# Last cross-attention: the closing norm of two groups moved from VectorE to ScalarE and GpSimd

### What does this kernel compute?

```python
def _L3_xattn_ref(x, context, Wq, Wkv, null_kv, Wout, ln_scale, ln_bias):
    ...
    q = q * scale
    sim = jnp.einsum('bhid,bhjd->bhij', q, k)          # 16 heads, 64 keys and a null key
    attn = jax.nn.softmax(sim, axis=-1)
    out = jnp.einsum('bhij,bhjd->bhid', attn, v)
    out = out.transpose(0, 2, 1, 3).reshape(b, -1, INNER)
    out = jnp.einsum('bnf,fd->bnd', out, Wout)
    mu = jnp.mean(out, axis=-1, keepdims=True)
    var = jnp.var(out, axis=-1, keepdims=True)
    return (out - mu) * jax.lax.rsqrt(var + EPS) * ln_scale + ln_bias

x = x + jnp.tanh(g_xattn[3]) * _L3_xattn_ref(_layernorm(x, axis=-1), ctx_2048, ...)
x = x + jnp.tanh(g_ffn[3]) * _L3_ffn_ref(_layernorm(x, axis=-1), ...)
```

### Which lines change?

For groups 0 and 1 the closing norm leaves VectorE. ScalarE computes `(out - mean) * rstd` in place in four iterations (7, 8, 11, 12), GpSimd scales it by ln_scale and adds it to X (`add_group`, after its division of tiles 9 and 13). Group 2 stays on VectorE in iterations 14 and 15, group 3 behind the loop. The next stage's statistics of group 0 are taken in iterations 10 and 11 and those of group 1 in iteration 14; ScalarE normalises these groups for the next stage in iterations 13 to 15. GpSimd also takes over the product of ln_scale and the gate.

```diff
@@ interleave, group
+    def interleave(self, other, own_places, other_places):
+
+        self.order, other.order = own_places, other_places
+        other.groups_before = self.groups_before
...
-        return self.groups_before + self.stride * g
+        return self.groups_before + (self.stride * g if self.order is None else self.order[g])
@@ -2664,6 +2669,9 @@
     KV_BANK, FOLD_BANKS = (4, 7, 4, 6, 6), ((1, 2), (1, 2), (1, 2), (7, 6), (7, 6))
     KEYS_COPIED = 2 * FIRST + 16
 
+    OWN_AT = {7: (0, 1), 8: (2, 3), 11: (4, 5), 12: (6, 7)}
+    FOLLOWING_AT = {14: (2, 3), 15: (4, 5, 6, 7)}
+
     def __init__(self, c):
         self.c, self.all_added = c, NG
         sc, d = c.scratch(), c.d
@@ -2925,8 +2933,9 @@
     def pool(self, g):
         c, s = self.c, self.s
         self.norm.pool(g)
-        shift = self.affine[:, 1, :]
+        scale, shift = self.affine[:, 0, :], self.affine[:, 1, :]
         c.pool_chain.link(g, g.tensor_scalar(shift, shift, c.gates[:, 3:4], None, ALU.mult))
+        self.scale_ready = c.pool_chain.step(g.tensor_scalar(scale, scale, c.gates[:, 3:4], None, ALU.mult))
         self.norm.wait_normed(g, NT)
         for j in range(NT):
             g.wait_ge(s["summed"], 2 * (j + 1))
@@ -2938,13 +2947,38 @@
             if j % 2 and j < 2 * NG:
                 tiles = c.X[:, GROUP * (j // 2):GROUP * (j // 2) + GROUP, :]
                 c.pool_chain.link(g, g.tensor_tensor(tiles, tiles, bc(shift[:, None, :], (P, GROUP, D)), ALU.add))
-            if j % GROUP == 2 and j > GROUP:
-                self.post.pool_group(g, j // GROUP - 1)
-            if j % GROUP == 1 and j > 2 * GROUP:
-                self.following_pool(g, j // GROUP - 2)
+            q = j // GROUP
+            if j in (6, 10):
+                self.post.negate_means(g, q - 1)
+                self.post.pool_group(g, q - 1)
+                self.post.offset_group(g, q - 1)
+            elif j in (9, 13):
+                self.add_group(g, q - 2)
+            elif j == 12:
+                self.following_pool(g, 0)
+            elif j == 14:
+                self.post.pool_group(g, q - 1)
+        self.following_pool(g, 1)
         self.following_pool(g, NG - 2)
         self.post.pool_group(g, NG - 1)
         self.following_pool(g, NG - 1)
+
+    def add_group(self, g, q):
+
+        c, s, tiles = self.c, self.s, slice(GROUP * q, GROUP * q + GROUP)
+        rows, sums = c.XN[:, tiles, :], c.X[:, tiles, :]
+        g.wait_ge(s["out_copied"], GROUP * q + 9)
+        c.pool_chain.link(g, g.tensor_tensor(rows, rows, bc(self.affine[:, 0:1, :], (P, GROUP, D)), ALU.mult))
+        g.tensor_tensor(sums, sums, rows, ALU.add).then_inc(s["added"], 1)
+
+    def normalize_own(self, a, tiles):
+
+        c, post, q = self.c, self.post, tiles[0] // GROUP
+        a.wait_ge(c.rstd_done, 2 * (post.group(q) + 1))
+        a.wait_ge(c.pool_chain.sem, post.offsets[q])
+        for j in tiles:
+            a.activation(c.XN[:, j, :], c.XN[:, j, :], ACT.Identity, bias=c.offset[:, j:j + 1],
+                         scale=c.rstd[:, j:j + 1])
 
     def following_pool(self, g, q):
 
@@ -3058,9 +3092,13 @@
             copy_turned(j)
             if j + 2 < NT:
                 exponentials(j + 2)
+            if j in self.OWN_AT:
+                self.normalize_own(a, self.OWN_AT[j])
+            if j in self.FOLLOWING_AT:
+                self.next.norm.normalize_act(a, self.FOLLOWING_AT[j])
             copy_result(j)
-            if j >= 9:
-                self.next.norm.normalize_act(a, (j - 9,))
+            if j == 13:
+                self.next.norm.normalize_act(a, (0, 1))
 
     def dve(self, v):
         c, s, own, bank = self.c, self.s, self.own, self.c.bank
@@ -3112,9 +3150,6 @@
                 negate_nulls(1)
             if j + 1 < NT:
                 sums(j + 1)
-            if j == 0:
-                own.link(v, v.tensor_scalar(self.affine[:, 0, :], self.affine[:, 0, :], c.gates[:, 3:4], None,
-                                            ALU.mult))
             self.norms_between(v, j)
         last = range(NT - 2, NT)
         self.post.tile_stats(v, last, s["out_copied"])
@@ -3126,25 +3161,26 @@
 
         c, s, scale, following = self.c, self.s, self.affine[:, 0, :], self.next.norm
         q, step = j // GROUP - 1, j % GROUP
-        if step == 0 and q >= 1:
-            following.tile_stats(v, range(GROUP * q - 2, GROUP * q))
         if q < 0:
             return
         first, second = range(GROUP * q, GROUP * q + 2), range(GROUP * q + 2, GROUP * q + GROUP)
-        if step == 0:
-            self.post.tile_stats(v, first, s["out_copied"])
-        elif step == 1:
-            self.post.tile_stats(v, second, s["out_copied"])
-        elif step == 2:
+        if step < 2:
+            self.post.tile_stats(v, second if step else first, s["out_copied"])
+        elif j in (10, 11):
+            v.wait_ge(s["added"], 1)
+            following.tile_stats(v, (0, 1) if j == 10 else (2, 3))
+        elif j == NT - 2:
+            v.wait_ge(s["added"], 2)
+            following.tile_stats(v, (4, 5, 6, 7))
+            v.wait_ge(c.pool_chain.sem, self.scale_ready)
             self.half_added = c.dve_chain.step(self.post.add_tiles(v, q, first, scale, c.X))
-        else:
+        elif j == NT - 1:
             self.post.add_tiles(v, q, second, scale, c.X).then_inc(s["added"], 1)
             v.wait_ge(c.dve_chain.sem, self.half_added)
             following.tile_stats(v, first)
             v.wait_ge(s["added"], q + 1)
-            if q == NG - 2:
-                following.tile_stats(v, second)
-                self.post.tile_stats(v, range(GROUP * (NG - 1), GROUP * (NG - 1) + 2), s["out_copied"])
+            following.tile_stats(v, second)
+            self.post.tile_stats(v, range(GROUP * (NG - 1), GROUP * (NG - 1) + 2), s["out_copied"])
 
 
 class DispatchStage:
@@ -3326,7 +3362,6 @@
     def act(self, a):
         c, s, turn = self.c, self.s, self.norm.turn
         turn.act_group(a, 0)
-        self.norm.normalize_act(a, range(NT - 9, NT - 8))
         turn.act_group(a, 1)
         self.norm.normalize_act(a, range(NT - 8, NT - GROUP))
         turn.act_group(a, NG - 2)
@@ -3464,7 +3499,7 @@
             if kind is MaskedStage:
                 stages[-2].ln2.alternate(stages[-1].norm)
             if kind is DispatchStage:
-                stages[-2].post.alternate(stages[-1].norm)
+                stages[-2].post.interleave(stages[-1].norm, (0, 1, 3, 6), (2, 4, 5, 7))
         block = ctx.enter_context(nc.Block())
 
         dispatch = [st for st in stages if isinstance(st, DispatchStage)]
```

More of the change, by code:

```diff
@@ L129, in __init__ @@
         self.at = self.normed = 0
-        self.by_half = False
+        self.by_half, self.order = False, None
         self.offsets = {}
```

### Where does the old version spend its time?

One profiled execution on the slowest core, in us unless ns is written; L12 is line 12 of the kernel. 1 busy time (PEld: TensorE's weight loads), 2 busy tenths in 40 slices (PEclk: granted clock), 3 DMA queues, 4 the chain that ended last, 5 costly groups with the idle time before them and its releaser, 6 DMA issues. The chain is left out here.

```text
span 929.3 us, 14695 instructions
## 1 busy us (share of the span) xinstructions
PE 761.3 (82%) x4955; PEld 519.0 (56%) x4955; DVE 629.1 (68%) x1757; ACT 408.2 (44%) x896; POOL 374.9 (40%) x537
## 2 busy tenths in 40 slices
PE   3576999936898989897899699889999989886473
PEld 1555888814444445443535676557754457665363
DVE  4765322247788887773799976888967778994421
ACT  2034444403666666676244065435530047664310
POOL 6154334167655554500485333221101036543363
PEclk9967999976999999999999989999999989987697
DMA  7604776610000000000000000000010050001320
GB/s 195 266 26 133 205 218 201 206 38 9 15 14 13 12 7 2 1 1 1 1 0 1 1 1 1 1 1 1 1 69 0 22 160 2 23 24 45 91 55 28
DMA packets 52635, 48.59 MB, mean 52 GB/s; under 512 B 6900, under 2 KB 47751, under 8 KB 52306
## 3 DMA queue, kind: packets, MB, share of 16 engines
q1 hardware_dynamic: 49010, 40.06, 14.3%
q0 software_dynamic: 3552, 7.61, 3.0%
HBM read 38.47 MB, written 9.37 MB: 51 GB/s over the span
## 5 line engine op out<-in xcount | busy, mean ns | idle before, releaser
L1738 DVE TENSOR_REDUCE scratch<-psum 128x2 f32<-128x512 f32 (+1 forms) x160 | 106.6, 684 | 36.4 <-PE psum L1445 22.1
L1656 ACT ACTIVATE scratch<-psum 128x512 f32<-128x512 f32 x160 | 94.4, 603 | 67.3 <-PE psum L1465 67.3
L237 POOL TENSOR_SCALAR veps<-moments 128x4 f32<-128x4 f32 (+1 forms) x52 | 10.6, 205 | 239.9 <-DVE moments L158 238.2
L318 ACT ACTIVATE XT<-psum 128x512 f32<-128x512 f32 (+1 forms) x40 | 22.2, 561 | 119.6 <-PE psum L303 119.5
L941 DVE SCALAR_TENSOR_TENSOR scratch<-psum,b_block_bias,scratch 128x256 f32<-128x256 f32 (+1 forms) x48 | 18.6, 429 | 70.9 <-ACT scratch L1103 65.8
L1013 POOL DMA_INDIRECT scratch<-pair_rows,b_gather_at x39 | 39.2, 1005 | 65.2 <-PE psum L1157 42.3
L2616 PE MATMUL psum<-late,scratch 128*128 128x512 f32 x128 | 55.3, 592 | 0.0
L1465 PE MATMUL psum<-scratch,arena 128*128 128x256 bf16 x256 | 49.6, 276 | 5.4 <-ACT scratch L1636 4.4
L303 PE MATMUL psum<-ident,XN 128*128 128x128 f32 x144 | 27.8, 322 | 30.9 <-DVE XN L169 25.6
L1445 PE MATMUL psum<-arena 128*128 128x512 bf16 x128 | 50.8, 402 | 1.2 <-DVE scratch L1738 1.2
L240 POOL TENSOR_TENSOR rstd<-veps,minus_half 128x4 f32<-128x4 f32 (+1 forms) x52 | 49.1, 945 | 6.7 <-POOL veps L237 0.2
(11 more groups left out here) (471 smaller groups left out, 2042.6 us busy)
## 6 DMA issues: line engine op xcount, KB each, us to landing
arena<-in_L_ffn_w SPq DMA_DIRECT2D x72, 128.0 KB, 3.1
arena<-in_L_ffn_wg SPq DMA_DIRECT2D x24, 256.0 KB, 3.2
wide<-in_L_xattn_Wkv SPq DMA_DIRECT2D x1, 2048.0 KB
wide<-in_L_ffn_W SPq DMA_DIRECT2D x1, 2048.0 KB, 8.8
late<-in_L_ffn_W SPq DMA_DIRECT2D x8, 256.0 KB, 6.3
pair_results<-scratch SPq DMA_DIRECT2D x15, 128.0 KB, 3.5
folded_values<-arena SPq DMA_DIRECT2D x3, 512.0 KB, 4.7
scratch<-folded_values SPq DMA_DIRECT2D x3, 512.0 KB, 4.8
```

What stands on the lines that cost most here:

```text
L1656: a.activation(out, bank[3 + e % 2][:, :], ACT.Exp).then_inc(s["exp"], 1)
L1738: v.tensor_reduce(out, bank[m % 3][:, :].rearrange("p (h t) -> p h t", t=n), AX.X, ALU.max, negate=True).then_inc(s["maxed"], 1)
```

### How long did it take before?

| | |
|---|---|
| time, median of 3 runs | 929.79 us (929.17 to 930.35) |
| profiled execution | 931.02 us |
| its span | 929.3 us |
| TensorE busy | 761.3 us (82%) |
| VectorE busy | 629.1 us (68%) |
| ScalarE busy | 408.2 us (44%) |
| GpSimd busy | 374.9 us (40%) |
| granted TensorE clock, mean | 0.928 |

### What did the forecast say?

TensorE's 4.77 us pace bounds the loop unless VectorE's closing norm starves it. Gains of 8.6 and 1 us, less 1 us (GpSimd) and 0.6 us (statistics), take 929.8 to 921.8 us; predicted 922.0, range 919.3 to 926.3 us.

### Faster or slower?

New time over old: 0.989, so faster.

The kernel with the change took 920.91 us, median of 4 runs (916.99 to 921.70), beside 930.07 us for the kernel before (929.17 to 930.99): ratio 0.989, 95% interval 0.9863 to 0.9917. Two later comparisons of the same pair gave 0.9914 (0.9895 to 0.9932) and 0.9908 (0.9893 to 0.9923). So the change saves 7 to 9 us, about 0.9 to 1.1%.

The account below looks back on a forecast made before the run.

Parts of the forecast that it names:

- What starved TensorE: In the sixteen-tile loop, the closing norm on VectorE delays sums to GpSimd, so TensorE misses its 4.77 us pace.
- The first term, 8.6 us: Divisions of tiles 7 to 13: 37.23 us before, 28.6 us at TensorE's pace, so 8.6 us gained.
- What the closing norm cost VectorE: For two tiles beside GpSimd's wide multiplication, subtract-and-scale takes 2.21 us and the add 1.62 us on VectorE.
- The clock, 1 us: In the last tiles, where starved TensorE ran tile 13's transposes at the lower clock, about 1 us more gained.
- GpSimd's load, 1 us off: Two new 1.27 us operations per group behind a result-copy wait delay tiles after 9 and 13 about 0.5 us each.
- The statistics, 0.6 us off: Iterations where VectorE's moved statistics of the following norm cost more than TensorE's pace lose 0.6 us.
- The tail: The work after the loop stays as it was.
- The sum: Whole kernel: 8 us gained, 929.8 to 921.8 us; predicted 922.0 us.
- The way to a slower kernel: GpSimd's wait, new operations and hold on VectorE cost over 2 us in eight late divisions: about 933 us; slower, chance 0.05.

### Why was the prediction right?

**What starved TensorE.** The prediction held that the loop runs at TensorE's pace of 4.77 us a tile unless the closing norm on VectorE makes the divisions late. That was right, and it is the main cause of the gain. With the change made in full except that the closing norm of the two groups stayed on VectorE, the kernel took 928.1 us, against 922.3 us with it moved and 929.4 us for the kernel before in the same comparison; with one group moved and one not it took 926.0 us. Between the transposes of tile 0 and of tile 15 these kernels need 79.5, 73.2, 82.7 and 76.1 us. So moving the closing norm is worth 6.2 of the loop's 9.5 us, and the small moves that came with it (later statistics, ScalarE's order, the gate product on GpSimd) the other 3.2 us.

**The first term, 8.6 us.** It was to be the difference between 37.2 us for six tiles and six times 4.77 us. Measured: the divisions of tiles 7 and 13 moved from 37.23 to 28.89 us apart, 8.3 us. The term is a difference of two paces, so no operation's duration had to be guessed for it, which is why it came out so close. It was not the closing norm alone: by the transposes of the same tiles, 36.9 us became 36.0 us with the small moves and 29.0 us with the closing norm moved too.

**What the closing norm cost VectorE.** The prediction took 2.21 and 1.62 us for two operations each as their price while GpSimd's wide multiplication (the division) runs beside them. For the second pair it was GpSimd's addition of the norm's offset to X, from 792.54 to 793.89 us, that ran beside it. Most of either time was no work: the same pairs take 0.60 us where no wide GpSimd operation runs. With the operations cut to one column of 128, two of them still took 2.09 us, ending 0.2 us behind GpSimd's division, and the kernel took 925.0 us where 921 to 923.5 us had been expected. VectorE is held while GpSimd runs a wide operation on on-chip memory. Putting the same operations ahead of VectorE's sums, where no division ran, cut each pair to 0.6 us, yet the kernel still took 926.6 us. There the hold passed in part to the next small operation (0.17 us became 0.90 us), and the work stood ahead of the sums and delayed them. How the cost divides between hold, work and order was not separated.

**The clock, 1 us.** The prediction added about 1 us from the clock in the last tiles, without a working. Right in kind, short in size. Tile 13 to tile 15 went from 10.9 to 9.3 us, with the granted clock 0.69 before and 1.00 after. The 9.3 us still contain a delay by GpSimd's new operations; with those cut to one column this stretch took 8.5 us, so the full clock is worth 2.4 us. The lower clock was not the draw of one execution: three profiles of the kernel before all have 10.9 us there. But moving the closing norm is not needed to be rid of it. With that norm left on VectorE and only the small moves made, TensorE waited 1.49 and 1.71 us ahead of tiles 12 and 13, where the kernel before waited 1.28 and 2.05 us, and kept the full clock: 8.6 us. The prediction tied the lower clock to TensorE's starving, which these waits do not bear out, so that this term came out on the right side is in part luck. What the fall hangs on is open; the length of one wait does not decide it, since the kernel before also waited 2.51 us ahead of tile 8, and its transposes there took 1.09 us, a time at full clock.

**GpSimd's load, 1 us off.** The prediction took 1.27 us for each new operation, which is what each took, and put the delay at 0.5 us each for the tiles after 9 and 13. Measured 5.26 - 4.77 = 0.5 us for tile 10. Tile 14 came 5.26 us behind tile 13, where it came after 4.28 us with GpSimd's new operations cut to one column, so it was 1.0 us late; TensorE has no scores left to make there and its pace is shorter. Cutting these operations gave back 1.4 us of the loop. The reason was half right: the two operations do follow a wait for the result copy, and the division behind them starts without idle time. But when that wait was shortened tile 10 came just as late, because GpSimd then held VectorE's 16-column operation (1.11 us, not 0.17) and so its own next input.

**The statistics, 0.6 us off.** The prediction took off 0.6 us for iterations in which VectorE's statistics cost more than TensorE's pace. This term was not there. Apart from tile 10, which GpSimd delayed, the tiles from 8 to 13 came 4.70 to 4.79 us apart, TensorE's own pace. Moving the statistics later, together with the other small moves, even gave something: with the closing norm left on VectorE the loop was still 3.2 us shorter than before, 2.3 us of it the clock in the last tiles and 0.9 us between tiles 7 and 13. For the 0.9 us the prediction had no term of its own.

**The tail.** It was to stay as it was. From the transposes of tile 15 to ScalarE's last normalisation for the next stage it took 852.93 - 840.72 = 12.2 us before and 838.29 - 826.19 = 12.1 us after.

**The sum.** 922.0 us was forecast and 920.91 us measured, with 922.25 and 921.52 us in the two later comparisons: 8 us forecast, 7 to 9 us found. The loop itself gave more, 82.7 - 73.2 = 9.5 us, and its terms are 8.5 us from tile 7 to 13 and 2.4 us from 13 to 15, both read with GpSimd's new operations cut to one column, less 1.4 us for these operations. Against 8.6, 1, less 1 and less 0.6 us, the clock and the statistics were too cautious by 1.4 and 0.6 us, and GpSimd too cheap by 0.4 us. Whole times scatter by 2 us and more with the stages ahead of the loop (TensorE reached it between 754.2 and 759.8 us), so that the total came within about 1 us is partly luck; the order of the terms is not. The way to a slower kernel, GpSimd's work costing over 2 us more in each of eight tiles' divisions, did not come: its whole price was 1.4 us.

### What carries over to other kernels?

Work taken off a saturated engine in a pipelined loop is worth the distance between the present pace and the pace of the next engine, so subtract paces instead of adding up durations: here 37.2 - 28.6 us forecast and 8.3 us measured. A row that is several times longer beside another engine's operation than elsewhere may be waiting, and cutting its width will not help; look for where the other operation ends. When work goes to GpSimd beside a busy VectorE, spread it over iterations and release it where VectorE enters a long operation of one operand: done so, the loop took 71.8 us, as with GpSimd's new operations cut to one column. Spread over iterations without that release it took 73.5 us, no less than the 73.2 us with both operations in one iteration. Then look at what stands behind the loop, where 0.5 us went again; the time of the whole kernel was the same.

### What did the runs show of the hardware that was not expected?

- VectorE's operations with two operands in on-chip memory were held to the end of GpSimd's wide operations whatever their width: 2.09 us for two of 128x1, 1.11 us for one of 128x16 that takes 0.17 us alone. In the fourteen profiles 43 of the 16-column operations that close VectorE's shifting of the scores by their maxima started inside one of GpSimd's 128x512 operations, and all ended within 0.05 us of its end. The 128x1024 reductions (1.16 to 1.23 us), and the 128x512 operation that reads PSUM (0.69 us), kept their time beside them. Three rows of the kernel after show both: GpSimd's addition ends at 769.59, VectorE's operation on PSUM starts inside it and takes its 0.69 us, and the 16-column one behind ends at 769.62.

```profile
768.32 1.27 POOL L2949 TENSOR_TENSOR X<-X,g_affine 128x512 f32<-128x512 f32 x1
...
768.42 0.69 DVE L3125 TENSOR_TENSOR scratch<-psum,arena 128x512 f32<-128x512 f32 x1
769.03 0.59 DVE L3127 TENSOR_TENSOR scratch<-arena 128x16 f32<-128x16 f32 x1
```

- GpSimd's power operation did not hold VectorE to its end. In the kernel whose GpSimd operations were spread over iterations and released by VectorE's shifting, these rows of GpSimd and VectorE overlap, and VectorE's pair takes its usual 0.60 us:

```profile
829.32 1.12 POOL L245 TENSOR_TENSOR rstd<-veps,minus_half 128x4 f32<-128x4 f32 x1
829.50 0.60 DVE L186 SCALAR_TENSOR_TENSOR XN<-XN,moments,g_affine 128x128 f32<-128x128 f32 x2
```

  The Trainium skill, "SBUF — State Buffer", section "SBUF: two separate sides", states the lock for the whole instruction; for this 128x4 operation the rows do not bear that out, and the measurement decides. In the kernel after, a 16-column operation that started at 812.41, inside a power operation from 812.32 to 813.33, likewise took 0.16 us. Spans on GpSimd are rough, so how long it does hold is open.
- After TensorE had waited 2.05 us ahead of tile 13, its eight transposes took 1.90 us instead of 1.04 us, at the lower of its two clock levels (1.2 and not 2.4 GHz; the granted clock was 0.51 of full speed up to tile 14). All three profiles of the kernel before have it (1.90, 1.90 and 1.68 us). A wait of 2.51 us ahead of tile 8 in the same kernel was not followed by it: those transposes took 1.09 us.
